# Expert weights streamed per tile, hidden layers computed transposed, and one-hots built per token

## The diff under test

There are three parts. In both expert layers the hidden products take the weights as the stationary operand and the tokens as the moving one, in pieces of 128 columns, so that the result has the hidden units on the partitions; the copies out of PSUM and the turning are gone, and bias and activation read PSUM directly. The weights of these products are no longer resident: SyncE loads those of each tile's expert into one of three buffers (first layer, 1 MB a tile) or four (second layer, 1.5 MB a tile); only the last product's weights stay resident. In the product-key layer the low one-hot has its tokens outermost, and sixteen tensor_scalar operations with a scalar per partition build it in place of one tensor_tensor; the turning-over of a group's selection moves from quarter 11 to 13.

```diff
-    for x in range(NE - NA):
-        load_l0(e, m, s, io, x)
+    for x in range(NE - NA):
+        load_last0(e, m, s, io, x)
...
 # experts0_pe
-        for half in range(2):
-            for k in range(KD):
-                q = e.matmul(banks[:, B_H + half, :], m.xnt[:, n, k, :], m.weights[:, bass.ds(x * REG + k * F0 + half * 512, 512)],
-                             start=(k == 0), stop=(k == KD - 1))
-        q.then_inc(s["h_done"], 1)
...
-        for c in range(8):
-            q = e.transpose(banks[:, B_T2 + c // 4, (c % 4) * P:(c % 4 + 1) * P], m.hs[n][:, c * P:(c + 1) * P], m.ident[:, :])
-        q.then_inc(s["h_turned"], 1)
+        for half in range(2):
+            for c in range(4 * half, 4 * half + 4):
+                for k in range(KD):
+                    q = e.matmul(banks[:, B_H + 2 * (j % 2) + half, (c % 4) * P:(c % 4 + 1) * P], w[:, k, c * P:(c + 1) * P],
+                                 m.xnt[:, j % 2, k, :], start=(k == 0), stop=(k == KD - 1))
+            q.then_inc(s["h_done"], 1)
...
+def load_first0(e, m, s, io, j):
+    x = expert_of(e, m, j)
+    e.dma_start(m.first0[j % 3], io["w1T"][bass.ds(x, 1), :, :].rearrange("o (c p) f -> p (o c) f", p=P)
+                ).then_inc(s[f"ld_first{j % 3}"], 16)
+
 def experts0_sp(e, m, s, io):
+    e.wait_ge(s["tiles_ready"], 1)
+    for j in range(3):
+        load_first0(e, m, s, io, j)
     for j in range(1, GT + 1):
+        if j + 2 < GT:
+            e.wait_ge(s["h_done"], 2 * j)
+            load_first0(e, m, s, io, j + 2)
         store_ys_sp(e, m, s, j - 1, "ys_ready")
...
 # mix0_sp: between the two expert layers
-    for i in range(2, NT, 4):
-        mix_landed(e, s, i, 1, 0)
-        load_l1(e, m, s, io, n)
-        n += 1
+    e.wait_ge(s["y_done"], GT)
+    for x in range(GT // NT, NE):
+        load_last1(e, m, s, io, x)
     store_rows_sp(e, m, s, m.x_sb, "mixed", 0)
-    for x in range(n, NE):
-        load_l1(e, m, s, io, x)
...
 # experts1_pe
     def hidden(j, bank, src, chunks, offset, done):
-        for c in range(chunks):
-            q = e.matmul(banks[:, bank, :], src(c), m.weights[:, bass.ds(x[j] * REG + offset + c * M1, M1)],
-                         start=(c == 0), stop=(c == chunks - 1))
+        w = m.first1[j % FIRST1][:, offset:offset + chunks * M1].rearrange("p (k f) -> p k f", k=chunks)
+        for c in range(M1 // P):
+            for k in range(chunks):
+                q = e.matmul(banks[:, bank, c * P:(c + 1) * P], w[:, k, c * P:(c + 1) * P], src(k),
+                             start=(k == 0), stop=(k == chunks - 1))
         q.then_inc(s[done], 1)
...
-    def turned(bank, src, done):
...
+def load_first1(e, m, s, io, j):
+    x, w = expert_of(e, m, j), m.first1[j % FIRST1]
+    e.dma_start(w[:, 0:1024].rearrange("p (c f) -> p c f", c=KD),
+                io["W1"][bass.ds(x, 1), :, :].rearrange("o (c p) f -> p (o c) f", p=P)).then_inc(s[f"ld_second{j % FIRST1}"], 16)
+    e.dma_start(w[:, 1024:3072].rearrange("p (c f) -> p c f", c=M1 // P),
+                io["W2"][bass.ds(x, 1), :, :].rearrange("o (c p) f -> p (o c) f", p=P)).then_inc(s[f"ld_second{j % FIRST1}"], 16)
+
+
+def experts1_sp(e, m, s, io):
+    e.wait_ge(s["tiles_ready"], 2)
+    for j in range(FIRST1):
+        load_first1(e, m, s, io, j)
+    for j in range(GT):
+        if FIRST1 <= j + FIRST1 - 1 < GT and j > 0:
             e.wait_ge(s["h2_done"], j)
+            load_first1(e, m, s, io, j + FIRST1 - 1)
...
-TURN_FIRST = [4] + [11] * (GROUPS - 1)
+TURN_FIRST = [4] + [13] * (GROUPS - 1)
...
 # keyed_pe, spread
-                x = e.matmul(banks[:, B_G + n, t * NC:(t + 1) * NC], m.lo[n][:, :, t], m.hw[n][:, part, :, t],
+                x = e.matmul(banks[:, B_G + n, t * NC:(t + 1) * NC], m.lo[n][:, t, :], m.hw[n][:, part, :, t],
...
 # keyed_act, turn_over
+        e.copy(m.place_lo[i % 2], banks[:, B_TR, 2 * P:3 * P])
...
 # keyed_dve, spread
-        e.tensor_tensor(m.lo[n], m.iotax, one(m.turn[i % 2][:, 1, cols], P), ALU.is_equal)
+        for t in range(SUB):
+            at = k * SUB + t
+            e.tensor_scalar(m.lo[n][:, t, :], m.iota_lo, m.place_lo[i % 2][:, at:at + 1], None, ALU.is_equal)
```

More of the change, by code:

```diff
@@ L180, in memory @@
     m.tiles_hot = [m.ht[k][:, 0:3 * NT * GT // 2].bitcast(BF16).rearrange("p (m i j) -> p m i j", m=3, j=GT) for k in range(TOPK)]
+    m.first0 = [m.weights[:, x * REG:x * REG + 2048].rearrange("p (c f) -> p c f", c=KD) for x in range(NE - 3, NE)]
+    m.first1 = [m.weights[:, x * REG:x * REG + 3072] for x in range(NE - 4, NE)]
     m.mixb = [m.hs[n // 4][:, (n % 4) * D:(n % 4 + 1) * D] for n in range(8)]
@@ L198, in memory @@
         o = n * 2048
-        m.lo.append(attf[:, o:o + 1024].bitcast(BF16).rearrange("p (a t) -> p a t", t=SUB))
+        m.lo.append(attf[:, o:o + 1024].bitcast(BF16).rearrange("p (t a) -> p t a", t=SUB))
         m.hi.append(attf[:, o + 1024:o + 1280].bitcast(BF16).rearrange("p (a t) -> p a t", t=SUB))
@@ L225, in memory @@
     m.wpart = [m.xg[1 + n][:, 0:P * 3 // 2].bitcast(BF16).rearrange("p (a n) -> p a n", a=3) for n in range(2)]
+    m.iota_lo = m.iotap[:, 0:64].bitcast(BF16)
+    m.place_lo = [m.lower[:, :], m.ones[:, :]]
     m.wres = s0[:, 768:1024].rearrange("p (a n) -> p a n", a=2)
@@ L238 @@
 score_ready summed counted placed rows_ready inverse_summed slots_ready tiles_ready inverse_ready gate_diff gate_exp gate_ready
+ld_first0 ld_first1 ld_first2 ld_second0 ld_second1 ld_second2 ld_second3
 ld_xg0 ld_xg1 ld_xg2 st_ys0 st_ys1
-x_turned xgt_copied h_done h_copied_dve h_copied_act h_turned bcol_ready h_gelu y_done ys_ready
+x_turned xgt_copied h_done bcol_ready h_gelu y_done ys_ready
 ld_mix0 ld_mix1 ld_mix2 ld_mix3 ld_mix4 ld_mix5 ld_mix6 ld_mix7 mixed
 wgr_ready cond_gate x1_turned smx_ready gate_soft
-xb_turned xbt_copied h1_done h1_copied h1_turned h1_relu h2_done h2_copied h2_turned h2_relu y1_done ys1_ready bcol1_ready
+xb_turned xbt_copied h1_done h1_relu h2_done h2_relu y1_done ys1_ready bcol1_ready
 wkey_done wkey_copied scaled_n n_turned xn_ready
@@ L282, in constants_pool, with load_last0, load_last1 @@
             e.memset(v, 0.0).then_inc(s["vbd_zero"], 1)
[L285 to L289, removed]
-                io["w2T"][x].rearrange("(c p) f -> p c f", p=P)).then_inc(s["ld_w0"], 16)
[L293 to L299, removed]
+def load_last0(e, m, s, io, x):
+    e.dma_start(m.weights[:, x * REG + 2048:(x + 1) * REG].rearrange("p (c f) -> p c f", c=F0 // P),
+                io["w2T"][x].rearrange("(c p) f -> p c f", p=P)).then_inc(s["ld_w0"], 16)
+def load_last1(e, m, s, io, x):
+    e.dma_start(m.weights[:, x * REG + 3072:(x + 1) * REG].rearrange("p (c f) -> p c f", c=M1 // P),
                 io["W3"][x].rearrange("(c p) f -> p c f", p=P)).then_inc(s["ld_w1"], 16)
@@ L845 @@
 YS_STORES = [len(range(n, GT, 2)) for n in range(2)]
-B_X, B_H, B_T2, B_Y = 0, 1, 3, 5
+B_X, B_H, B_Y = 0, 1, 5
 def experts0_pool(e, m, s):
@@ L865, in inputs, with outputs @@
         q.then_inc(s["x_turned"], 1)
-    def outputs(j, x):
+    def outputs(j):
+        x = expert_of(e, m, j)
         by = B_Y + j % 2
@@ L877, in experts0_pe @@
     e.wait_ge(s["inverse_ready"], 1)
-    e.wait_ge(s["ld_w0"], 32 * NE)
     e.wait_ge(s["tiles_ready"], 1)
     inputs(0)
-    before = None
     for j in range(GT):
-        n = j % 2
-        x = expert_of(e, m, j)
+        w = m.first0[j % 3]
         e.wait_ge(s["xgt_copied"], j + 1)
-        if j > 0:
-            e.wait_ge(s["h_copied_dve"], j)
-            e.wait_ge(s["h_copied_act"], j)
+        e.wait_ge(s[f"ld_first{j % 3}"], 16 * (j // 3 + 1))
+        if j > 1:
+            e.wait_ge(s["h_gelu"], j - 1)
         for half in range(2):
-            for k in range(KD):
-                q = e.matmul(banks[:, B_H + half, :], m.xnt[:, n, k, :], m.weights[:, bass.ds(x * REG + k * F0 + half * 512, 512)],
-                             start=(k == 0), stop=(k == KD - 1))
-        q.then_inc(s["h_done"], 1)
-        if j > 0:
-            outputs(j - 1, before)
+            for c in range(4 * half, 4 * half + 4):
[3 more added lines that the diff above has]
+            q.then_inc(s["h_done"], 1)
         if j + 1 < GT:
             inputs(j + 1)
[L898 to L901, removed]
-        for c in range(8):
-            q = e.transpose(banks[:, B_T2 + c // 4, (c % 4) * P:(c % 4 + 1) * P], m.hs[n][:, c * P:(c + 1) * P], m.ident[:, :])
-        q.then_inc(s["h_turned"], 1)
-        before = x
-    outputs(GT - 1, before)
+        if j == 0:
+            e.wait_ge(s["ld_w0"], 16 * NE)
+        else:
+            outputs(j - 1)
+    outputs(GT - 1)
 def experts0_dve(e, m, s, own):
@@ L914, in inputs @@
         if j > 1:
-            e.wait_ge(s["h_done"], j - 1)
+            e.wait_ge(s["h_done"], 2 * (j - 1))
         e.tensor_copy(m.xnt[:, j % 2, :, :].rearrange("p c t -> p (c t)"), banks[:, B_X, 0:D]).then_inc(s["xgt_copied"], 1)
@@ L927, in experts0_dve @@
     for j in range(GT):
[L928 to L936, removed]
         x = expert_of(e, m, j)
```

(82 more changed lines are left out.)

## The program it belongs to

```python
# experts of layer 0, two per token
h1 = gelu(einsum('bth,efh->btef', x, w1) + b1)            # 256 -> 1024
expert_outputs = einsum('btef,efh->bteh', h1, w2) + b2    # 1024 -> 256
...
# experts of layer 1, two per token
h1 = relu(einsum('bsh,ehm->bsem', x, W1) + b1)            # 256 -> 512
h2 = relu(einsum('bsem,emn->bsen', h1, W2) + b2)          # 512 -> 512
out_e = einsum('bsen,enh->bseh', h2, W3) + b3             # 512 -> 256
...
# product keys: 8 heads, 64 x 64 keys, 16 kept
final_scores, pk = top_k(all_scores, K)
final_idx = take_along_axis(all_idx, pk, axis=-1)
hidden = gelu(einsum('btd,bthkd->bthk', x_norm, expert_down[final_idx])) * relu(final_scores)
out = einsum('bthk,bthkd->btd', hidden, expert_up[final_idx])
```

## The kernel as it stood

| what | value |
| --- | --- |
| time, median of 3 runs | 2044.73 us (2039.69 to 2045.53) |
| the profiled execution: its time, its span | 2042.29 us, 2040.8 us |
| PE busy | 1831.1 us (90%) |
| PE weight loads busy | 1409.3 us (69%) |
| DVE busy | 1332.6 us (65%) |
| ACT busy | 451.3 us (22%) |
| HBM read, written | 70.88 MB, 16.52 MB |
| first experts (chain of waits) | from 250 to 581 us |
| second experts (chain of waits) | from 663 to 982 us |
| product-key groups (chain of waits) | from 1068 us to the end |

### Its profile

One profiled execution on the slowest core, in us unless ns is written; L12 is line 12 of the kernel. 1 busy time (PEld: TensorE's weight loads), 2 busy tenths in 40 slices (PEclk: granted clock), 3 DMA queues, 4 the chain that ended last, 5 costly groups with the idle time before them and its releaser, 6 DMA issues.

```text
span 2040.8 us, 35767 instructions
## 1 busy us (share of the span) xinstructions
PE 1831.1 (90%) x12508; PEld 1409.3 (69%) x12508; DVE 1332.6 (65%) x5345; ACT 451.3 (22%) x1512; POOL 143.1 (7%) x166
## 2 busy tenths in 40 slices
PE   7877599999964999999529999999999999999999
PEld 3444366666653565555318979889798998979888
DVE  5994522222225333333388998989999898999993
ACT  4883133333322121221222010110101011010100
POOL 0000011111042111110320000000000000000000
PEclk9996599999975999999758595976959688695967
DMA  8000511211247111112340000000000000000000
GB/s 285 12 1 21 193 32 32 73 32 37 68 134 273 31 32 34 34 34 75 101 155 1 2 1 7 1 6 2 4 5 1 7 1 6 2 1 7 1 7 6
DMA packets 57747, 89.69 MB, mean 44 GB/s; under 512 B 6501, under 2 KB 42213, under 8 KB 57190
## 3 DMA queue, kind: packets, MB, share of 16 engines
q1 hardware_dynamic: 50758, 68.80, 9.9%
q0 software_dynamic: 6816, 18.62, 3.2%
HBM read 70.88 MB, written 16.52 MB: 43 GB/s over the span
## 4 chain that ended last, share of the span: by engine, by line
PE 65%; DVE 22%; DMA 2%; POOL 1%; issue 1%; ACT 1%; DVEq 0%; POOLq 0%; ACTq 0%
PE banks L1602 20%; PE banks L1145 10%; PE banks L891 7%; PE banks L873 7%; PE banks L1569 4%; PE banks L1183 3%; DVE hs L1426 3%; PE banks L1583 3%; DVE hs L1439 3%; PE banks L1400 3%; DVE ht L1429 2%; DVE hs L1434 2%; PE banks L1151 2%; PE banks L903 2%; PE banks L640 2%; DVE hs L1421 1%
## 5 line engine op out<-in xcount | busy, mean ns | idle before, releaser
L1602 PEld LDWEIGHTS banks<-att 128*128 128x128 bf16 x6144 | 415.1, 156 | 13.2 <-DVE att L1680 4.5
L1602 PE MATMUL banks<-att 128*128 128x32 bf16 x6144 | 421.0, 250 | 3.1 <-DVE att L1680 3.0
L1583 PE MATMUL banks<-weights 128*128 128x256 f32 x1024 | 259.6, 403 | 0.8 <-ACT weights L1321 0.8
L1569 PE MATMUL banks<-weights 128*128 128x256 f32 x1024 | 247.8, 390 | 0.0
L1583 PEld LDWEIGHTS banks<-weights 128*128 128x128 f32 x1024 | 209.3, 205 | 34.4 <-issue 2.1
L1569 PEld LDWEIGHTS banks<-weights 128*128 128x128 f32 x1024 | 199.7, 196 | 35.9 <-issue 8.6
L1642 ACT ACTIVATE weights<-banks 128x512 f32<-128x512 f32 x128 | 76.5, 597 | 616.2 <-PE banks L1569 601.7
L1678 DVE TENSOR_TENSOR att<-weights,xg 128x2048 bf16<-128x2048 bf16 x128 | 155.9, 1218 | 0.0
L891 PE MATMUL banks<-weights,tokens 128*128 x312 | 146.1, 611 | 0.7 <-DVE tokens L916 0.7
L873 PE MATMUL banks<-weights,ht 128*128 x624 | 142.9, 382 | 2.6 <-ACT ht L957 2.6
L873 PEld LDWEIGHTS banks<-weights,ht 128*128 128x128 f32 x624 | 119.6, 192 | 35.8 <-issue 21.1
(11 more groups left out here) (249 smaller groups left out, 2411.6 us busy)
## 6 DMA issues: line engine op xcount, KB each, us to landing
rows_out<-ys SPq DMA_DIRECT2D x78, 128.0 KB, 1.7
weights<-in_w1T SPq DMA_DIRECT2D x8, 1024.0 KB, 13.5
weights<-in_w2T SPq DMA_DIRECT2D x8, 1024.0 KB, 12.6
weights<-in_W SPq DMA_DIRECT2D x16, 512.0 KB
weights<-in_W SPq DMA_DIRECT2D x8, 1024.0 KB
weights<-in_downT SPq DMA_DIRECT2D x4, 1024.0 KB, 5.2
weights<-in_up SPq DMA_DIRECT2D x4, 1024.0 KB, 7.4
weights<-in_xT SPq DMA_DIRECT2D x4, 512.0 KB, 5.1
```

What stands on the lines that cost most here:

```text
L1569: x = e.matmul(banks[:, B_OUT + n, 0:D], m.hid[:, c, n * P:(n + 1) * P], m.up[:, c, :], start=(c == 0), stop=(c == NC - 1))
L1583: x = e.matmul(banks[:, b, h * G2:(h + 1) * G2], m.downT[:, c, (2 * q + h) * P:(2 * q + h + 1) * P], m.xnT[:, c, g * G2:(g + 1) * G2], sta ...
L1602: x = e.matmul(banks[:, B_G + n, t * NC:(t + 1) * NC], m.lo[n][:, :, t], m.hw[n][:, part, :, t], start=(part == 0), stop=(part == 2))
```

## Expected

It took the matrix engine to bound the expert stages, and matrix engine and VectorE to be nearly balanced in the product keys' steps. 2044.7 - 69 + 10 - 15 - 5 = about 1966 us, range 1915 to 2035.

## On the chip

Run time went up by 4.5%.

The changed kernel took 2135.93 us (median of 4 runs, 2132.97 to 2137.03), the kernel before 2045.13 us in the same comparison: a ratio of 1.0448, with a 95% interval of 1.0426 to 1.0469. It is slower by 90.8 us, where 1966 us had been forecast.

The account below looks back on a forecast made before the run.

Parts of the forecast that it names:

- The step that failed: Product keys' steps: sixteen small VectorE operations at 65 to 130 ns each, likeliest 1.3 us a step; -5 us booked, turning-over included.
- The rival: Product keys: small VectorE operations at 130 ns or more, +83 us, plus late weight streaming: 2080 us; slower overall 0.12.
- late weights: Second expert stage: weight streaming late by 0.7 us a tile, +27 us, within the strongest way to slower.
- The slack on which the estimate leaned: Product keys' steps: VectorE's slack of 0.23 us, which the small operations would use up; VectorE then holds the step.
- The matrix engine set the pace of the expert stages: Both expert stages: matrix engine busy almost throughout, 317.16 us of 319.30 in the second, at clock 0.99.
- dropping the transposes: Expert stages: eight hidden-layer transposes per tile, about 0.88 us, go; 2 x 39 x 0.88 = 69 us saved.
- the pieces of 128 columns: Expert hidden products: four times as many, 128 moving columns instead of 512, each with its load in 0.11 us; same streaming time.
- Streaming 1.5 MB per tile fits: Second expert stage: weights need about 210 GB/s at 7.1 us a tile, under an estimated 340 GB/s ceiling.
- The stretch between the expert stages: Interval of 81.7 us between the expert stages: loses most of its weight loads, 15 us taken off.
- the two starts: Start of each expert stage: 5 us for the first weight load, 10 us in all.
- the streaming with its loads and the stretch: Expert stages and the interval between: -69 us transposes, +10 us first loads, -15 us interval; 74 us forecast.

## Looking back

### Why the prediction was wrong

**The main cause.** In the product keys' steps of 16 tokens, sixteen small VectorE operations took the place of one, and made VectorE the engine that sets the pace. Before, a low one-hot of 16 tokens took 1.22 us, PE was busy throughout a step of 3.28 us, and VectorE's own work filled nearly all of it. The sixteen take 2.60 us, a step takes 4.65, and PE waits 1.61 us in it. With the low one-hots alone put back, and the streamed weights kept, the kernel took 1974.7 us, 66 us less than before; so the one-hots cost 157 us, and the net is the 91 us that were lost.

**The step that failed** is the estimate that a small operation would occupy VectorE for 65 to 130 ns, likeliest 1.3 us for sixteen, booked as -5 us with the later turning-over. It was made from the duration of a single conversion of 128 elements, 222 ns, less a guess for the overlap of neighbours. The operations start 162 ns apart. Operations of 64 columns start 146 ns apart, so, if the time grows evenly with the columns, an estimated 33 ns of the 162 go to the 128 elements and 129 ns are fixed. With a constant in place of the scalar that each partition reads from SBUF they start 102 ns apart: 60 ns belong to that read, and the conversion from which the estimate was made has no such scalar. The Trainium skill's page "VectorE: DVE Perf Modes", section "The TRN2 errata — SBUF-src ops pay a fixed extra latency per instruction", says that a fixed cost falls on every instruction and that many small tiles pay it each time; the spacings of 162 and 146 ns agree with that.

**The rival was named, and given too little.** The strongest way to slower was small operations at 130 ns or more, +83 us, together with late weights, and all ways to slower had a chance of 0.12. Its first half is what happened, at 162 ns in place of the 130 at which it was priced, and the weights were not late. The slack on which the estimate leaned was also smaller than the busy time suggested: it was 0.23 us a step by busy time, while a full VectorE step with two selection operations took 3.20 us of the 3.28. A step that both engines fill can only lose from more VectorE work.

**What held.** The matrix engine set the pace of the expert stages, and dropping the transposes paid. A tile of the first experts fell from 8.19 to 7.25 us, of the second from 7.97 to 7.30: 39 x (0.94 + 0.67) = 63 us, where 69 had been forecast. The shortfall is in the second stage, where the pieces of 128 columns take 0.112 us each and the same columns in wide pieces took 0.107; the 48 of a tile cost 0.2 us more than the 12 wide ones did. In the first stage the hidden products of a tile took 3.57 us, not more than the 3.65 of before. Streaming 1.5 MB per tile fits, at 230 GB/s and a DMA share of 0.69: in the second stage PE waited for no weight load.

**Two terms that came to nothing.** The stretch between the expert stages was to lose 15 us with its weight loads, and the two starts were to cost 10. The stretch measured 81.1 us before and 82.0 after, from the last output product to the first hidden one. The timelines point to why, though no run tries it. With fewer loads in the way, mixing the 16 token tiles took PE 37 us from first to last instead of 43; but PE waited 11.8 us instead of 8.1 for the first of them, while six last-product weight loads, issued together, were under way, and 7.5 us instead of 3.8 for the next stage's first rows, while the streamed weights were loading. The first stage's start moved by only 1.1 us.

**What contiguity did.** It shortened PE's 48 matmuls of a step from 3.28 to 3.04 us at the same granted clock of 0.50. That is 0.24 us that nothing could use, since VectorE gave up 1.4 us more for it. With the same layout built by a single operation the kernel took 2084.3 us: still slower than before, because that operation, with the index repeated along its innermost axis, took 2278 ns in place of 1219. The later turning-over was not tried by itself. With the low one-hots put back it is the one difference from the kernel before that is left in the product-key groups: their first step came 58.6 us earlier, and from there to the end the profiled execution took 927.2 us in place of 935.1. So of the 66 us some 8 can be the turning-over's and the rest the streaming's, where 74 had been forecast for the streaming with its loads and the stretch.

### What to carry to other kernels

Before one VectorE operation is cut into many, read how far apart small operations of the same form start, not how long one lasts or how many elements it has: here sixteen operations of 128 bf16 elements with a scalar per partition took 2.60 us, and one of 2048 took 1.22. Where two engines fill the same step, a saving on the one is worth no more than the slack of the other. And a change in several parts should be timed in its parts: the streamed weights and transposed hidden products alone, with the later turning-over, are a kernel of 1974.7 us.

### What the runs showed of the hardware

- A scalar per partition, read from SBUF, costs VectorE 60 ns in each tensor_scalar: the same operations start 162 ns apart with it and 102 ns apart with a constant.
- A stationary operand of 128 bf16 columns loads faster when its columns are adjacent: the mean weight load was 125 ns, against 156 ns with a stride of 16 elements, and 48 loads with their matmuls took 3.04 us against 3.28, both at a granted clock of 0.50.
- A weight load of 128 x 128 float32 hides behind a product of only 128 moving columns: 32 such pairs took 3.57 us, with PE busy throughout, at a granted clock of 0.99.
- In the second experts PE once stood still for 5.2 us with no wait that the profile shows. The same happened once with the low one-hot put back (5.9 us), with the operations cut in two (4.9 us), with the constant (5.6 us) and with the one operation (5.7 us), and not in the second experts of the kernel before. In all five it stood before the same matmul of the program, which points to the program rather than to chance; its cause stays open.
